# A decoder layer on eight cores: projection bias on TensorE, the rounding of h on VectorE, odd rows for the block scales, the last h in two parts

## The chip, the cores and the metric

The kernel runs on all 8 cores of one Trainium2 chip, each with its eighth of the batch; nothing is exchanged between them. The time is device microseconds of the slowest core, as a median over runs. In the profile PE is TensorE's matmuls and PEld its weight loads, DVE is VectorE, ACT is ScalarE, POOL is GpSimd, and SP is SyncE, which here issues every DMA. Lines such as L1143 are lines of the kernel before.

## What is computed

One decoder layer on x, (64, 128, 256) in float32, with a context of the same shape and 16 heads of width 16. The reference, cut to what matters:

```python
h1 = x + self_attention(layernorm(x))          # x @ W_attn + b_attn, T5 relative bias, causal softmax,
                                               # y @ W_proj + b_proj
h2 = h1 + cross_attention(layernorm(h1), ctx)  # scores / 4, key mask, softmax, @ Wo.T
out = h2 + fp4_linear(silu(fp4_linear(n, w_gate)) * fp4_linear(n, w_up), w_down)   # n = layernorm(h2), width 704

def fp4_quant_dequant(x):                      # blocks of 16 along the last axis, of activations and weights alike
    scale = max(max|x| / 6, 1e-12)
    idx = searchsorted([0.25, 0.75, 1.25, 1.75, 2.5, 3.5, 5.0], |x / scale|)
    return [0, 0.5, 1, 1.5, 2, 3, 4, 6][idx] * sign(x) * scale
```

The vector h, 704 wide, is what enters the last fp4_linear, so it is quantised once for each of a core's sequences.

## The kernel before, in words

**Stages.** A core has N = 8 sequences of 128 tokens. The work on one is cut into six stages: L (layer norm, q, k, v and row maxima of the self-attention), A (its scores, softmax, values and projection, and the next layer norm), B (cross-attention), C (its projection, the third norm, quantisation of x), D (gate and up products in four chunks of 176 columns, tanh, h) and E (quantised h, down product, store). Step t runs stage L of sequence t, A of t-1, B of t-2, C of t-3, D of t-4 and E of t-5, for t from 0 to 12; from step 5 to step 7 all six run side by side. All tensors stay on the chip; inputs and weights are loaded once, at the start.

**Order.** Each engine's program is a long list of calls written out by hand, such as `h_units(6)`, `h_constants(6)`, `exps_A0(7)`; the number is the step. An engine does them in this order and waits on semaphores. The two PSUM banks `work0` and `work1` go from use to use in the order that the table USES gives. So whatever is late on one engine holds everything behind it in that engine's list.

**Precision.** Float32 values are held as two float16 parts: ScalarE writes the leading part (`take`, L695), VectorE the remainder (`rest`, L1198), and TensorE multiplies hi by hi, hi by lo and lo by hi. For softmax probabilities ScalarE computes exp twice (L731, L734) and GpSimd subtracts (`probabilities_lo`, L430, 64 times); TensorE's product with v (`probs_times_v`, L1869) waits for that.

**Projection bias.** `bp_once` makes bp = W_proj^T b_v + b_proj once (TensorE L2149, VectorE L1450). GpSimd adds it to x for each sequence (`add_projection_bias`, L386, the calls `L_add_bias(t)`); `A_residual` waits for that and adds the projection (`token_major`, L1801, six matmuls of 256 columns) to x.

**Quantisation.** `to_units` on VectorE: the largest magnitude of each block (L1129), the scale (L1132: one `tensor_scalar` with two operations on a few columns), its reciprocal (L1135), and the product (L1137), then y is in units of its block's scale. The rounding to the grid is y + c - c with a constant c that follows |y|. For h ScalarE writes c = ROUND |y| (`magnitude`, L680), VectorE raises it to at least ROUND (`round_limit`, L1143), and GpSimd does the rest (`round_units`): L393 adds c, L396 subtracts it, L399 multiplies by the scale, the calls `round_h_0`, `round_h_1`, `round_h_2`; then TensorE transposes hq (L1897), ScalarE and VectorE take the two parts of hqT, and `down` (L1905, 18 matmuls of 256 columns) makes the output, which `store_output` (L1300) adds to the residual. The last h (t = 12) is rounded by VectorE alone (`round_last_h`, L1287 to L1291). x goes the same way with `round_constant` in place of the limit (`quantise_x`; GpSimd's `round_x_0` to `round_x_2`). The MLP weights are quantised in four batches during the first steps, GATE, UP, TAILS and DOWN (`batch_to_units`, `batch_constant`, `round_batch` on GpSimd L409 to L415, or on VectorE L1173 to L1179), and transposed in nine pieces.

**Loads.** SyncE issues all loads in one list (L304 to L333); the tensors land about in that order. The first use of `xt[:, 2:N]` is `L_moments(2)` on VectorE, that of `ctxt[:, 1:N]` is `A_ctxT(2)`, and the first scores (`scores_A01(1)`) need `rowf` and the maxima of the first sequence, `max_L0(0)` to `max_L3(0)`.

## Time and profile before

| | us |
|---|---|
| median of 3 runs | 319.86 |
| lowest and highest | 316.98, 320.73 |
| the profiled execution's own time | 316.73 |
| its span, slowest core (core 5) | 314.8 |
| spans of the eight cores | 311.5 to 314.8 |
| mean granted TensorE clock of the cores | 0.886 to 0.918 |

The span is from the first to the last instruction of a core; the execution's own time is 1.9 us longer, for what lies around it. Busy shares of an engine are averages over stages with different limits. PEclk is the TensorE clock that was granted, as a share of 2.4 GHz.

### The profile page before, as it was taken

How to read it: one execution, taken by the hardware profiler on the slowest of the kernel's cores; microseconds unless marked ns; L12 is line 12 of the kernel's file. 1: busy time of each engine (PE TensorE's matmuls, PEld its weight loads, DVE VectorE, ACT ScalarE, POOL GpSimd, SP SyncE). 2: the span in 40 equal slices, each digit the busy share in tenths (PEclk: the TensorE clock that was granted, in tenths of full speed). 3: DMA queues.
4: the chain of work that ended last, by engine and by line, in shares of the span. 5: the costliest groups of instructions: out<-in, count | busy, mean ns of one | idle time of the engine just before them, and what ended most of it. 6: DMA issues, size and time to landing. Idle time of an engine off the chain costs nothing.

```text
span 314.8 us, 7847 instructions; the slowest of 8 cores (311.5 to 314.8 us)
## 1 busy us (share of the span) xinstructions
PE 256.0 (81%) x3114; PEld 172.0 (55%) x3114; DVE 240.8 (76%) x516; ACT 164.4 (52%) x366; POOL 197.1 (63%) x239
## 2 busy tenths in 40 slices
PE   1867867867989899998899999887997987786644
PEld 1533434454567577666656676565765664464333
DVE  2789999857459858977986899498778768659582
ACT  3983832652765575757446673665364553531321
POOL 5559999986733755859377573935766283683600
PEclk9985785778999799999979999999897899689969
DMA  4998000000000000000000000000000000000000
GB/s 104 235 311 267 11 2 1 2 0 2 2 0 2 2 3 2 3 0 3 2 17 2 3 3 19 0 2 2 19 2 1 2 17 3 1 19 0 17 2 33
DMA packets 8634, 8.80 MB, mean 28 GB/s; under 512 B 979, under 2 KB 7700, under 8 KB 8598
## 3 DMA queue, kind: packets, MB, share of 16 engines
q1 hardware_dynamic: 8598, 8.30, 9.1%
q8 instruction: 25, 0.41, 0.5%
q14 instruction: 11, 0.09, 0.1%
HBM read 7.25 MB, written 1.05 MB: 26 GB/s over the span
## 4 chain that ended last, share of the span: by engine, by line
PE 38%; POOL 20%; DVE 17%; issue 9%; SPq 6%; ACT 6%; DMA 2%; POOLq 1%; DVEq 0%; ACTq 0%
POOL probs_lo L430 9%; PE gu L1888 5%; PE work L1792 5%; PE work L1801 4%; PE scoreT L1854 3%; PE pv L1869 3%; PE work L1905 3%; PE work L1780 2%; PE score L1814 2%; DMA raw_v_B<-wv_b 2%; PE score L1823 2%; SPq L298 2%; PE scoreT L1847 2%; DVE negmax_A L1233 2%; DVE negmax_B L1233 2%
## 5 line engine op out<-in xcount | busy, mean ns | idle before, releaser
L430 POOL TENSOR_TENSOR probs_lo<-probs,probs_hi 128x512 f16<-128x512 f32 x64 | 76.8, 1212 | 49.9 <-ACT probs L734 47.9
L731 ACT ACTIVATE probs_hi<-scoreT 128x512 f16<-128x512 f32 x64 | 38.3, 598 | 28.0 <-PE scoreT L1854 27.8
L734 ACT ACTIVATE probs<-scoreT 128x512 f32<-128x512 f32 x64 | 38.5, 602 | 0.1
L1888 PE MATMUL gu<-wgu,xqT 128*128 128x352 f16 x180 | 32.7, 319 | 3.6 <-DVE mlp L1227 2.2
L1905 PE MATMUL work<-wd,hqT 128*128 128x256 f16 (+1 forms) x144 | 21.2, 304 | 5.9 <-DVE hqT L1198 5.5
L1888 PEld LDWEIGHTS gu<-wgu,xqT 128*128 128x128 f16 x180 | 16.4, 99 | 13.6 <-DVE mlp L1227 4.4
L1233 DVE TENSOR_REDUCE negmax_A<-score 128x4 bf16<-128x512 f32 x32 | 21.0, 683 | 2.9 <-PE score L1823 2.7
L1233 DVE TENSOR_REDUCE negmax_B<-score 128x4 bf16<-128x512 f32 x32 | 20.7, 683 | 2.6 <-PE score L1823 2.4
L1905 PEld LDWEIGHTS work<-wd,hqT 128*128 128x128 f16 (+1 forms) x144 | 14.5, 108 | 11.7 <-DVE hqT L1198 6.0
L724 ACT ACTIVATE th<-gu 128x176 f32<-128x176 f32 x30 | 9.6, 319 | 18.3 <-PE gu L1888 18.2
L1224 DVE SCALAR_TENSOR_TENSOR th<-th,gu 128x176 f32<-128x176 f32 x30 | 10.0, 332 | 8.9 <-ACT th L724 8.3
L695 ACT ACTIVATE hqT<-work 128x256 f16<-128x256 f32 (+1 forms) x16 | 7.4, 489 | 15.3 <-PE work L1897 15.3
L1869 PE MATMUL pv<-vaug_B,probs_hi 128*128 128x17 f16 x256 | 13.4, 172 | 2.3 <-POOL probs_lo L430 2.2
L1869 PEld LDWEIGHTS pv<-vaug_B,probs_hi 128*128 128x128 f16 x256 | 11.9, 97 | 5.9 <-issue 2.8
L1854 PE MATMUL scoreT<-qm_A,khl_A 32*128 32x256 f16 x192 | 14.4, 286 | 0.0
L1869 PEld LDWEIGHTS pv<-vaug_A,probs_hi 128*128 128x128 f16 x256 | 12.4, 99 | 3.6 <-issue 1.5
L1854 PE MATMUL scoreT<-qm_B,khl_B 32*128 32x256 f16 x192 | 14.2, 284 | 0.0
L1836 PE MATMUL scoreT<-biasT,ident 128*128 128x512 f16 x32 | 13.9, 436 | 0.1
L1792 PE MATMUL work<-xnT_A,split_qk_A 128*128 128x128 f16 x192 | 14.0, 219 | 0.0
L1837 PE MATMUL scoreT<-biasT,ident 128*128 128x512 f16 x32 | 13.7, 427 | 0.0
L1869 PE MATMUL pv<-vaug_A,probs_hi 128*128 128x17 f16 x256 | 13.3, 173 | 0.4 <-POOL probs_lo L430 0.4
L393 POOL TENSOR_TENSOR mlp<-mlp 128x704 f32<-128x704 f32 x7 | 11.7, 1670 | 2.8 <-DVE mlp L1143 2.8
(231 smaller groups left out, 743.8 us busy)
## 6 DMA issues: line engine op xcount, KB each, us to landing
out<-outt SPq DMA_DIRECT2D x8, 128.0 KB, 1.7
ctxt<-ctx SPq DMA_DIRECT2D x1, 896.0 KB, 10.5
xt<-x SPq DMA_DIRECT2D x1, 768.0 KB, 10.5
mlp<-w_down SPq DMA_DIRECT2D x1, 704.0 KB, 11.7
mlp<-w_gate SPq DMA_DIRECT2D x1, 640.0 KB, 8.1
mlp<-w_up SPq DMA_DIRECT2D x1, 640.0 KB, 9.0
raw_qk_A<-wqk_a SPq DMA_DIRECT2D x1, 512.0 KB, 5.4
raw_qk_B<-wqk_b SPq DMA_DIRECT2D x1, 512.0 KB, 9.8
```

Source lines behind the costliest of these rows:

```text
L430: nc.gpsimd.tensor_tensor(probs_lo[:, u % 4, :], probs[:, u % 2, :], probs_hi[:, u % 4, :], ALU.subtract).then_inc(sem("probs_lo"), 1)
L731: nc.scalar.activation(probs_hi[:, u % 4, :], scoreT[u % 2][:, :], ACT.Exp).then_inc(sem("probs_hi"), 1)
L734: nc.scalar.activation(probs[:, u % 2, :], scoreT[u % 2][:, :], ACT.Exp).then_inc(sem("probs"), 1)
L1233: nc.vector.tensor_reduce(negmax[OF[s]][:, p, 0:HB], score[p % 2][:, :].rearrange("p (h t) -> p h t", h=HB), AX_X, ALU.max, negate=True).t ...
L1792: last = nc.tensor.matmul(bank[:, c * P:(c + 1) * P], split[OF[s], "qk"][:, wx, k, cols], src[:, sx, k, :], start=(s != "L" and k == 0 and ...
L1801: last = nc.tensor.matmul(bank[:, 0:D], src[:, sx, k, :], w[:, wx, k, :], start=(k == 0 and wx + sx == 0), stop=(k == KT - 1 and (wx, sx) ...
L1836: nc.tensor.matmul(bank[:, :], ident16[:, :], biasT[:, 0, HB * p:HB * (p + 1), :], start=True, stop=False)
L1837: nc.tensor.matmul(bank[:, :], ident16[:, :], biasT[:, 1, HB * p:HB * (p + 1), :], start=False, stop=False)
L1854: last = nc.tensor.matmul(scoreT[p % 2][:, 2 * c * P:2 * (c + 1) * P], khl[s][rows, kp, c, :], qm[s][rows, :, qp, c, :], start=False, stop ...
L1869: last = nc.tensor.matmul(pv[:, head * VW:(head + 1) * VW], pr[:, u % 4, h * P:(h + 1) * P], vaug[s][:, vx, head, :], start=(px + vx == 0) ...
L1888: last = nc.tensor.matmul(bank[:, 0:2 * CW].rearrange("p (a f) -> p a f", a=2), xqT[:, sx, k, :], wgu[:, wx, k, :, c * CW:(c + 1) * CW], s ...
L1905: last = nc.tensor.matmul(bank[:, 0:D], hqT[0:w, sx, k, :], wd[0:w, wx, k, :], start=(k == 0 and wx + sx == 0), stop=(k == FT - 1 and (wx, ...
```

## The change

**Projection bias.** `bp_once` keeps bp as two float16 parts in `bp16` (ScalarE takes the first, VectorE the second), and `A_proj` opens its bank with two matmuls of the identity with them. `L_add_bias` is gone from GpSimd's list, eight calls.

**Rounding of h.** `to_units` gives -y for h; ScalarE still writes c = ROUND |y|; VectorE does v = max(c, ROUND) + v and then v = max(c, ROUND) - v, two `scalar_tensor_tensor` of 704 columns in the place where the limit stood. GpSimd keeps only `round_h_2`. `round_h_0` and `round_h_1` are gone, seven calls each.

**Odd rows.** The input of L1132 is given as an odd number of rows (9 rows of 2 columns for x, with two columns of padding that are cleared once; 11 of 4 for h; 5 of 16 and 11 of 8 for weight batches; 3 of 11 for the first part of the last h), the output as before.

**The last h** goes in two parts, columns 0 to 527 as soon as three chunks are there, and 528 to 703 after the fourth. Each part has its own magnitudes on ScalarE and rounding on VectorE; the last `down` is issued as tiles 0 to 3 and tiles 4 and 5.

**Order.** The lists of all engines, USES and the loads are sorted anew. In the loads, w_down stays last, and `ctx[0]`, `ctx[1:N]` and `x[2:N]` now stand behind wv_b and w_up, `rowf` behind them, and the mask next to last. GpSimd hands the first two passes of TAILS to VectorE and takes the third, and hands the third pass of DOWN to VectorE. The remainder of wp_b (`weight_remainder(5)`) comes after the probabilities of step 2. The diff, cut to its core (USES and the lists are left out, but for the end of VectorE's, from step 10 on):

```diff
+ODD_ROWS = {33: 3, 16: 9, 44: 11, 80: 5, 88: 11}
+HCUT = FF // NCH * (NCH - 1)
+LAST_H = (("hq", 7, slice(0, HCUT), slice(0, HCUT // BLK), NCH - 1), ("hz", 0, slice(HCUT, FF), slice(HCUT // BLK, FF // BLK), NCH))
...
-        xamax = sb("xamax", [P, D // BLK])
-        xscale = sb("xscale", [P, D // BLK])
+        xamax = sb("xamax", [P, D // BLK + 2])
+        xscale = sb("xscale", [P, D // BLK + 2])
...
-            def to_units(name, n, v, amax, scale, inv, factor):
+            def to_units(name, n, v, amax, scale, inv, factor, sign=1.0):
...
-                nc.vector.tensor_scalar(scale[0:rows, 0:blocks], amax[0:rows, 0:blocks], 1.0 / 6.0, factor * TINY,
-                                        ALU.mult, ALU.max).then_inc(sem(f"{name}_scale"), 1)
+                odd = ODD_ROWS.get(blocks, 1)
+                cols = blocks + 2 if blocks == D // BLK else blocks
+                nc.vector.tensor_scalar(scale[0:rows, 0:cols], amax[0:rows, 0:cols].rearrange("p (a n) -> p a n", a=odd),
+                                        1.0 / 6.0, factor * TINY, ALU.mult, ALU.max).then_inc(sem(f"{name}_scale"), 1)
...
-                nc.vector.scalar_tensor_tensor(by_block(v, width), by_block(v, width), 1.0 - 2.0 ** -23,
+                nc.vector.scalar_tensor_tensor(by_block(v, width), by_block(v, width), sign * (1.0 - 2.0 ** -23),
                                                spread(inv, rows, width), ALU.mult, ALU.mult).then_inc(sem(f"{name}_y"), 1)
+
+            def round_negated(name, n, v, c):
+                dve.wait_ge(sem(f"{name}_abs"), n + 1)
+                nc.vector.scalar_tensor_tensor(v, c, ROUND, v, ALU.max, ALU.add).then_inc(sem(f"{name}_up"), 1)
+                dve.wait_ge(sem(f"{name}_up"), n + 1)
+                nc.vector.scalar_tensor_tensor(v, c, ROUND, v, ALU.max, ALU.subtract).then_inc(sem(f"{name}_round"), 1)
...
             def h_constant(b):
-                round_limit("hq", b, hc)
+                round_negated("hq", b, hh[b % 2], hc)
...
+            def last_h_to_units(part):
+                name, n, cols, blocks, chunks = LAST_H[part]
+                dve.wait_ge(sem("gu_free"), NCH * (N - 1) + chunks)
+                to_units(name, n, hh[(N - 1) % 2][:, cols], hamax[:, blocks], hscale_last[:, blocks], hinv[:, blocks], 2.0, -1.0)
+
+            def round_last_h(part):
+                name, n, cols, blocks, _ = LAST_H[part]
+                round_negated(name, n, hh[(N - 1) % 2][:, cols], hc[:, cols])
+                width = cols.stop - cols.start
+                dve.wait_ge(sem(f"{name}_round"), n + 1)
+                nc.vector.tensor_tensor(by_block(hq[:, cols], width), by_block(hh[(N - 1) % 2][:, cols], width),
+                                        spread(hscale_last[:, blocks], P, width), ALU.mult).then_inc(sem(f"{name}_done"), 1)
...
             def bp_once():
-                dve.wait_ge(sem("bp_up"), 1)
-                nc.vector.tensor_scalar(bp[:, :], gu[:, 0:D], 1.0 / WS, None, ALU.mult).then_inc(sem("bp_ready"), 1)
+                dve.wait_ge(sem("bp_hi"), 1)
+                nc.vector.tensor_tensor(bp16[:, 1, :], gu[:, 0:D], bp16[:, 0, :], ALU.subtract).then_inc(sem("bp_ready"), 1)
...
-            def token_major(t, use, w, src):
+            def token_major(t, use, w, src, bias=None):
                 bank, full = opened(t, use)
+                if bias is not None:
+                    for x in range(2):
+                        nc.tensor.matmul(bank[:, 0:D], ident16[:, :], bias[:, x, :], start=(x == 0), stop=False)
...
             def E_down(t):
                 taken(t, ("E", "hT0"))
-                taken(t, ("E", "hT1"))
-                down(t)
+                if t < STEPS - 1:
+                    taken(t, ("E", "hT1"))
+                down(t, range(FT) if t < STEPS - 1 else range(4))
+
+            def downb_once(t):
+                taken(t, ("E", "hT1"))
+                down(t, range(4, FT))
...
             D_gated_2(10)
             C_quantise(10)
             D_gated_3(10)
             h_units(10)
-            E_store(10)
             C_xqT(10)
             h_constants(10)
+            E_store(10)
             D_gated_0(11)
             D_gated_1(11)
+            E_hT1(11)
             D_gated_2(11)
+            hua_once(11)
             D_gated_3(11)
-            E_hT1(11)
-            h_units(11)
             E_hT0(11)
-            h_constants(11)
-            h_last(11)
+            hra_once(11)
+            hub_once(11)
             E_store(11)
+            hrb_once(11)
             E_hT0(12)
             E_hT1(12)
             E_store(12)
```

SyncE now issues in this order: table and bucket twice, x[0], ident, wv_a, wqk_a, parity, bp_a, bqk_a twice, bv_a, wp_a, x[1], w_gate, wqk_b, wv_b, w_up, ctx[0], ctx[1:N], x[2:N], c_row (into `rowf`), wp_b, the tails of w_gate and w_up, mask, w_down. `hua_once` and `hub_once` are `last_h_to_units(0)` and `(1)`, `hra_once` and `hrb_once` are `round_last_h(0)` and `(1)`. On VectorE `E_hT0(10)` and `E_hT1(10)` now stand ahead of `C_residual(10)`, which they followed. On ScalarE `magnitude_batch(DOWN)` now stands ahead of `exps_A0(2)` and not behind `exps_A1(2)`. On TensorE the list from step 11 on is now `D_gate_up_0`, `D_gate_up_1`, `E_hT0`, `E_hT1`, `D_gate_up_2`, `D_gate_up_3`, `E_down`, where both transposes followed `D_gate_up_3`.

## Rows read from the trace of the kernel before

**Rows 1.** Page, part 1: busy us (share of the span) and instructions of each engine.

```profile
PE 256.0 (81%) x3114; PEld 172.0 (55%) x3114; DVE 240.8 (76%) x516; ACT 164.4 (52%) x366; POOL 197.1 (63%) x239
```

**Rows 2.** Busy times of three stretches of core 5: PE, PEld, DVE, ACT, POOL, PEclk.

```profile
28.00:64.00 36.00, 26.67 (x258) 15.36 (x255) 34.45 (x44) 17.49 (x34) 35.61 (x30) 0.72 0.09 29
64.00:290.00 226.00, 201.03 (x2556) 138.41 (x2556) 172.97 (x401) 123.19 (x288) 139.38 (x175) 0.93 0.02 5
...
290.00:315.00 25.00, 12.70 (x74) 7.78 (x74) 14.12 (x29) 4.94 (x11) 5.74 (x5) 0.86 0.05 16
```

**Rows 3.** Waits of PE between 64 and 290 us: us, times, longest.

```profile
PE work L1780 <- ACT xn L675: 3.7, 1, 3.7
PE work L1897 <- DVE qm_B L1215: 3.1, 3, 2.1
PE pv L1869 <- POOL probs_lo L430: 2.6, 4, 1.0
...
PE scoreT L1839 <- ACT probs L734: 2.2, 4, 1.2
...
PE work L1905 <- DVE qm_A L1215: 0.4, 1, 0.4
```

**Rows 4.** Chain of waits, start us and us.

```profile
20.67 7.41 DMA raw_v_B<-wv_b
...
64.91 0.61 ACT xn L675
```

**Rows 5.** Groups of instructions by form.

```profile
L396 POOL TENSOR_TENSOR mlp<-mlp 128x704 f32<-128x704 f32 x7 | 11.8, 1679 | 0.2
...
L1801 PE MATMUL work<-split_p_A,attT_A 128*128 128x256 f16 x48 | 8.4, 323 | 2.4 <-DVE attT_A L1198 2.4
...
L386 POOL TENSOR_TENSOR xt<-xt,bp 128x256 f32<-128x256 f32 x8 | 6.7, 843 | 3.3 <-ACT xn L675 3.3
...
L1143 DVE TENSOR_SCALAR mlp<-mlp 128x704 f32<-128x704 f32 x8 | 6.6, 828 | 2.9 <-ACT mlp L680 2.9
```

**Rows 6.** GpSimd in order of time, 50 to 60 us.

```profile
51.38 1.26 POOL L409 TENSOR_TENSOR mlp<-mlp,wc 64x512 f32<-64x512 f32 x1
...
57.01 1.15 POOL L422 TENSOR_TENSOR split_p_B<-raw_p_B,split_p_B 128x512 f16<-128x512 f32 x1
...
58.80 2.72 POOL L430 TENSOR_TENSOR probs_lo<-probs,probs_hi 128x512 f16<-128x512 f32 x2
```

**Rows 7.** SyncE's issues in order of time.

```profile
12.89 1.47 SPq L325 DMA_DIRECT2D xt<-x  x1
...
21.29 0.47 SPq L331 DMA_DIRECT2D ctxt<-ctx  x1
```

**Rows 8.** DMA issues: count, KB, us from issue to landing.

```profile
ctxt<-ctx SPq DMA_DIRECT2D x1, 896.0 KB, 10.5
xt<-x SPq DMA_DIRECT2D x1, 768.0 KB, 10.5
```

**Rows 9.** VectorE's block scales, L1132: ns min/median/max.

```profile
L1132 DVE TENSOR_SCALAR xscale<-xamax x8: 174/363/1076, 102.7 to 287.2; 128x16 f32<-128x16 f32 x8
L1132 DVE TENSOR_SCALAR hscale<-hamax x8: 186/187/1172, 130.8 to 300.9; 128x44 f32<-128x44 f32 x8
L1132 DVE TENSOR_SCALAR wscale<-wamax x4: 202/572/2375, 17.2 to 53.2; 128x80 f32<-128x80 f32 x2, 64x32 f32<-64x32 f32 x1, 128x88 f32<-128x88 f32 x1
```

**Rows 10.** VectorE's product with the inverse scale, L1137.

```profile
L1137 DVE SCALAR_TENSOR_TENSOR mlp<-mlp,hinv x8: 891/892/1328, 131.8 to 301.6; 128x704 f32<-128x704 f32 x8
```

**Rows 11.** VectorE and TensorE in order of time, last 18 us.

```profile
297.60 0.34 DVE L1227 SCALAR_TENSOR_TENSOR mlp<-th,pv 128x176 f32<-128x176 f32 x1
...
303.15 4.13 PE L1905 MATMUL work<-wd,hqT 128*128 128x256 f16 x18 [3.94 <-DVE hqT L1198]
...
305.76 0.89 DVE L1291 TENSOR_TENSOR mlp<-mlp,hscale 128x704 f32<-128x704 f32 x1
...
312.21 0.42 DVE L1300 SCALAR_TENSOR_TENSOR outt<-work,raw_qk_B 128x256 f32<-128x256 f32 x1 [2.37 <-PE work L1905]
```

More of the change, by code:

```diff
@@ L1478, in _ @@
             batch_constant(UP)
+            batch_to_units(TAILS)
             piece_remainders(0)
-            batch_to_units(TAILS)
+            L_k(1)
             L_q(1)
-            L_k(1)
+            max_L0(1)
+            B_v(2)
+            L_moments(3)
             piece_remainders(1)
+            max_L1(1)
             divide_A(1)
-            max_L0(1)
-            max_L1(1)
+            L_v(1)
+            max_L2(1)
+            max_L3(1)
             A_ctxT(2)
-            B_v(2)
             batch_constant(TAILS)
-            max_L2(1)
-            L_moments(3)
-            L_v(1)
-            max_L3(1)
             L_xnT(2)
@@ L1496, in _ @@
             A_attT(1)
-            round_batch(TAILS, 2)
+            round_batch(TAILS, 0)
+            batch_constant(DOWN)
             piece_remainders(2)
+            round_batch(TAILS, 1)
             A_residual(1)
-            batch_constant(DOWN)
             round_batch(DOWN, 0)
-            L_moments(4)
             B_yT(2)
@@ L1601, in _ @@
             max_B3(5)
+            E_hT1(5)
             h_units(5)
@@ L1801, in token_major @@
                         last = nc.tensor.matmul(bank[:, 0:D], src[:, sx, k, :], w[:, wx, k, :],
-                                                start=(k == 0 and wx + sx == 0),
+                                                start=(bias is None and k == 0 and wx + sx == 0),
                                                 stop=(k == KT - 1 and (wx, sx) == PRODUCTS[-1]))
@@ L1898, in transpose_h, with down @@
                 last.then_inc(full, 1)
-            def down(t):
-                bank, full = opened(t, ("E", "down"))
-                for k in range(FT):
+            def down(t, tiles):
+                bank, full = opened(t, ("E", "down")) if tiles.start == 0 else (work[work_of(t, ("E", "down"))], None)
+                if full is None:
+                    full = sem(f"work{work_of(t, ('E', 'down'))}_full")
+                for k in tiles:
                     w = min(P, FF - k * P)
@@ L1907, in down @@
                                                 stop=(k == FT - 1 and (wx, sx) == PRODUCTS[-1]))
-                last.then_inc(full, 1)
+                if tiles.stop == FT:
+                    last.then_inc(full, 1)
             def bias_products(j):
```

820 lines of the change are left out of this document (400 added, 420 removed), and 24 rows, old and new, of the table USES.

## The prediction, made before any run of the change

> **What bounds the kernel now.** I read in this order: the busy shares, the stretches, the waits of TensorE, the chain, and then the rows of what the change touches. Over the whole span TensorE is busy 81%, VectorE 76%, GpSimd 63% [rows 1]; that alone says little. By stretches there are three kernels in one [rows 2]. From 28 to 64 us VectorE (34.45 of 36 us) and GpSimd (35.61 of 36) are full and TensorE runs at a granted clock of 0.72. From 64 to 290 TensorE is busy 201.0 of 226 us at 0.93, VectorE 173.0, GpSimd 139.4: TensorE bounds it, and 25.0 us of it are gaps. From 290 to the end nothing is full (TensorE 12.7 of 25): a chain of short steps for the last two h. The reader is to see in the waits of TensorE [rows 3] who makes the gaps: GpSimd's remainders 2.6 us, ScalarE's exps 2.2, one wait of 3.7 for xn, and a list of twelve lines that VectorE ends, from 3.1 down to 0.4 us. In the chain the start hangs on a load (wv_b, 7.41 us from 20.67 on) and later on GpSimd's list, until xn of stage A is made at 64.91 [rows 4]; that is the wait of 3.7.
>
> **The start, 0 to 65 us.** Removed from GpSimd ahead of the A normalisation: four bias additions of 0.84 on average [rows 5], 3.4; two passes over TAILS, of which one is 1.26 [rows 6], 2.5; the remainder of wp_b, 1.15 [rows 6], put off. That is 7.1 us of a full queue. Removed from VectorE: the block scales of the weights took up to 2.375 us where the shortest took 0.202 [rows 9]. Columns don't explain that: the x scale has 16 columns and took 0.174 to 1.076. It waits for something that isn't in its own list, and the rows of GpSimd show it in long instructions at such times. If odd rows end that, some 2.9 us go from the weights' four (my estimate: 0.2 for each of the four is left of some 3.7 us). VectorE takes two passes over TAILS for one, about even.
>
> Against this stand the loads. They land in the order of issue. ctx[1:N], issued at 21.29, landed 10.5 later, at 31.8, with 6.4 MB in before and with it; x[2:N], issued at 12.89, landed at 23.4, with 4.2 MB [rows 7, 8]. In the new order 5.2 MB stand before and with x[2:N], so on the line between these points it lands at 27.4, 4 us later. `L_moments(2)` waits for it, and behind that stand `max_L2(0)`, two remainders and `max_L3(0)`, so the first transposed scores start about 1.1 us later than now. GpSimd is busy with GATE until then, and VectorE starts UP 2.5 us later but loses the long scale of 2.375 there. So neither the 7.1 nor the 2.9 us come through whole: GpSimd would be early, but `exps_A0(2)` now stands behind `magnitude_batch(DOWN)`, which needs VectorE's pass over DOWN. I take -2.0 us at 65 us, between +1.1 (only the late load) and -6.5 (GpSimd's queue alone decides), nearer to the first since VectorE is as full as GpSimd [rows 2].
>
> **The middle, 65 to 290 us.** TensorE gets 16 matmuls of 256 columns. Eighteen such took 4.13 us at the low clock [rows 11], 0.23 each, so at the full one, twice as fast, 0.115: +1.8 us, with +3.7 as the upper end; as TensorE bounds this part, all of it counts.
>
> GpSimd loses 14 passes of 1.68 [rows 5], 23.5 us, four bias additions, 3.4, and the third pass of DOWN, some 2.6: 139 becomes 110 us. Its remainders stand behind less, so TensorE's wait for them goes (2.6, and 0.5 for hq), and half or more of the waits for exps, which wait for a remainder when two units are under way. I take -6.0 for these with what ScalarE's list loses of other waits; the ends are 0 and -9.
>
> VectorE gets two passes of 704 columns with two tensors in SBUF for each of seven h. No row shows max with add on them, but L1137 is the same kind of instruction on the same width: 0.891 us at least, 1.328 at most [rows 10], and the two-tensor pass L1291 took 0.89 [rows 11]. With 1.0 each, 14.0 us come, and the limit goes, seven of 0.828 [rows 5], 5.8. The scales of x and h took up to 1.08 and 1.17 where 0.17 and 0.19 are the floor [rows 9]; over sixteen the excess is some 3.7 us, which I count as gone. The time of L1132 in one piece per column isn't shown; the reciprocal of the same width took 0.25 and 0.43, so it lies between the floor and that, and I take the floor plus 0.03. With the third pass of DOWN, 1.6, VectorE is 6 us fuller, 179 of 226. It is at 79% then and hides most of it; a quarter on TensorE's path is +1.5 us. If the cover were gone, it is the whole 6. What is late next is VectorE: h is rounded while the maxima and the remainders stand behind it.
>
> The sorted lists may shift any wait by some tenths either way, and I give them no value. Fewer gaps also raise the granted clock: at 0.93 over 226 us the loss is some 15 us of clock, and I take 0.3 of it back. Sum: +1.8 - 6.0 + 1.5 - 0.3 = -3.0.
>
> The Trainium skill speaks against VectorE's part: by "SBUF — State Buffer", section "Who interferes with whom", a VectorE instruction with two inputs in SBUF contends with a GpSimd instruction that reads SBUF, and one of them is blocked for the other's whole length. By that each of the 14 passes could cost a whole GpSimd pass; the trace agrees only in part, since eight instructions of this kind have a median of 0.892, on their floor [rows 10]. The slow rival below is priced with their longest.
>
> **The end, 290 to 315 us.** Now the last chunk of the last h is done at 297.94, its rounding at 306.65, and the last store starts at 312.21 [rows 11]. Meanwhile `down` of the h before held TensorE for 4.13 us from 303.15 on, to 307.28, so the last transposes would not have started earlier than that even with an earlier h. In two parts, three quarters of the units are made before the last chunk (-0.7 of a pass of 0.89, and likewise for the others); the limit pass is gone; from the last rounding to the store there are 12 matmuls less in the way, as these start on tiles 0 to 3. That is worth about 3.5 us. On the other side VectorE rounds the h before (2 x 0.89 less the limit's 0.5) ahead of `D_gated_0(11)`, +1.0, and TensorE transposes ahead of chunk 2, +0.5. I take -2.0, between +0.5 and -4.
>
> **The sum.** -2.0 - 3.0 - 2.0 = -7.0 us on an own time of 316.73 (span 314.8 and 1.9 around it), so 309.7. That execution is 3.1 us under the median, 319.86; the same 7.0 off the median gives 312.9.
>
> **The rivals.** (1) The middle gives nothing: TensorE's gaps are refilled by VectorE, which ended twelve of the listed waits and gets fuller. Then +1.8 + 1.5 stand against -2.0 and -2.0: 319.2. For it: TensorE bounds this part. Against it: GpSimd's 29 us less.
> (2) The gaps close by half (-12.5) with +1.8 and -4.0 outside: 305.2. For it: every engine but TensorE has slack from 64 to 290 [rows 2]; against it: nearly every wait there is below 4 us, and each has its own cause.
> (3) The odd rows don't do what they say. Rows that touch may be taken as one run of even length, and the excess of the scales stays: 2.9 us at the start and 3.7 in the middle, half of each on the path, so 3.3 less gain: 316.2. For it: nothing in the trace has such a shape. By the Trainium skill, "Vector Engine (DVE) Microarchitecture Reference", section 5.1, the mode in which one source takes both ports needs outermost counts that are both even, or odd and equal; an odd count against an even run would shut it off, if the rows aren't merged. The spread of 0.174 to 1.076 [rows 9] fits a lock on a shared port, but doesn't show the cure.
> (4) Slower: VectorE's two passes on h are in front of what TensorE needs next, and each meets a GpSimd pass and takes 1.328 [rows 10]: 7 x (2 x 1.328 - 0.828) = 12.8 us, plus 1.8, with GpSimd's saving worth nothing, less 4.0 outside: +10.6, 330.5. It decides as soon as more than a sixth of the 12.8 us is on the path with nothing saved elsewhere; from two thirds on it is over 2%. For it: VectorE is the most frequent releaser of TensorE's waits; against it: the median of 0.892.
>
> **How the numbers follow.** Chances: forecast 0.40 (own range 310 to 316), (1) 0.22, (2) 0.20, (3) 0.08, (4) 0.10. The range reaches into (2) and over (1): 303.5 to 321, with about 0.07 below and 0.12 above. Two per cent is 6.4 us, 313.5 and 326.3, about what a measurement of this kernel tells from no change. Faster: (2) whole and a bit over half of the forecast, with little of the others: 0.48. Slower: nearly all of (4), 0.09. Same: 0.43.
>
> **What would show it.** GpSimd near 165 us of busy time, VectorE near 240, 16 more matmuls of 256 columns; L1132's successors all at 0.17 to 0.25 us (else rival 3); the new passes at 0.89 to 1.0 (else rival 4); x[2:N] landing near 27.4; xn of stage A near 63; TensorE's gaps between 65 us and the first chunk of the last h near 20 us and not 25; from the last chunk to the last store under 13 us where 14.3 stand now. The prediction is wrong if TensorE's gaps stay at 25 (rival 1) or fall to half (rival 2).

## The result, and the profile after

The changed kernel takes 323.72 us (median of 4 runs, 322.73 to 324.45) beside 318.42 for the kernel before on the same chip: a ratio of 1.017 (95% interval 1.010 to 1.024). It is slower by 1.7%, clear of no change, where 312.9 us was forecast. Its profiled execution took 322.73 us, with a span of 320.6 on core 5.

Busy time of each engine in the changed kernel:

```profile
PE 258.8 (81%) x3130; PEld 176.3 (55%) x3130; DVE 240.5 (75%) x532; ACT 164.3 (51%) x368; POOL 160.4 (50%) x215
```

Beside [rows 1], GpSimd lost 36.7 us, TensorE got 16 matmuls and 2.8 us, VectorE stayed where it was. All three are near what was forecast, and the time still rose: totals don't tell what a change is worth.

The chain that ended last, by engine:

```profile
PE 53%; DVE 23%; ACT 7%; issue 5%; DMA 4%; SPq 4%; POOL 2%; POOLq 0%; DVEq 0%; ACTq 0%
```

Before, it was PE 38%, POOL 20%, DVE 17%. GpSimd has left the chain. That is what the change was to do; VectorE and TensorE filled the place.

The three stretches (us, then PE, PEld, DVE, ACT, POOL, PEclk, DMA share, GB/s):

```profile
28.00:64.00 36.00, 24.93 (x240) 15.08 (x240) 32.01 (x50) 18.75 (x37) 27.09 (x22) 0.76 0.11 33
64.00:290.00 226.00, 199.80 (x2582) 139.01 (x2581) 171.25 (x397) 123.08 (x289) 115.26 (x158) 0.95 0.02 5
290.00:315.00 25.00, 16.04 (x84) 9.71 (x83) 19.53 (x47) 5.61 (x14) 4.19 (x6) 0.74 0.03 11
```

Against [rows 2]: VectorE (32.01 of 36 us for 34.45) and GpSimd (27.09 for 35.61) are no longer full at the start, and TensorE did less there, not more. In the middle TensorE's gaps are 26.2 us, where they were 25.0. The third row ends 5.6 us ahead of the end of this longer span; in the last 25 us of each span, on core 5, TensorE's granted clock is 0.64 where it was 0.86, and it is busy 16.1 us where it was 12.7.

TensorE's waits between 64 and 290 us, the longest lines:

```profile
PE score L1821 <- DVE negmax_B L1221: 2.7, 6, 0.9
PE gu L1895 <- DVE mlp L1215: 2.0, 5, 0.6
PE scoreT L1846 <- ACT probs L699: 1.6, 2, 1.2
PE work L1884 <- DVE negmax_B L1221: 1.6, 3, 0.9
PE pv L1876 <- POOL probs_lo L428: 1.4, 2, 1.2
```

Against [rows 3] the wait of 3.7 us for xn is down to 1.3, and that is the longest left. What is there instead are many of about 1 us or less, mostly for VectorE.

**Milestones.** The steps of this kernel repeat so exactly that they serve as a clock. I took the start of four instructions on every core: VectorE's first aggregate of stage A (mv_A), its first and its last copy of attT_B (stage B's attention, steps 3 and 10), and its last store. Means over the eight cores of one profiled execution each, with the ratio to the kernel before. The ratios leave out slow executions, in which half of the chip's cores run at a lower clock, and the profiled ones of b_odd, b_hround and b_relief are such, but each half by itself gives their third column within 0.2 us of the value here:

| kernel | first mv_A | first attT_B | to the last attT_B | from there to the last store | ratio |
|---|---|---|---|---|---|
| before | 60.8 | 91.0 | 189.3 | 30.3 | |
| changed | 62.8 | 91.4 | 193.7 | 29.8 | 1.017 |
| b_odd | 61.4 | 91.8 | 189.1 | 30.3 | 0.996 |
| b_bias | 60.8 | 90.7 | 189.4 | 30.2 | 0.995 |
| b_hround | 61.5 | 92.3 | 194.9 | 30.6 | 1.016 |
| b_three | 60.8 | 90.8 | 195.5 | 30.3 | 1.017 |
| b_late | 61.3 | 91.1 | 191.6 | 29.4 | 1.005 |
| b_relief | 61.2 | 93.0 | 188.4 | 30.3 | 0.992 |
| b_double | 61.2 | 92.1 | 190.9 | 30.5 | 1.009 |
| b_bias_split | 60.9 | 90.4 | 189.6 | 27.8 | 0.992 |
| b_loads | 62.9 | 93.0 | 189.2 | 30.4 | 1.013 |
| b_full | 61.2 | 91.1 | 192.6 | 29.1 | 1.003 |
| b_full_loads | 62.5 | 92.8 | 193.3 | 28.9 | 1.017 |
| a_loads | 64.3 | 93.3 | 194.2 | 29.5 | 1.020 |
| a_pool34 | 63.0 | 91.3 | 194.6 | 29.4 | 1.021 |
| a_undo | 63.4 | 92.2 | 204.6 | 32.3 | 1.054 |
| b_stride | 61.1 | 92.2 | 189.2 | 30.3 | 1.003 |
| b_gap | 60.9 | 90.6 | 183.6 | 30.6 | 0.987 |
| best | 60.8 | 90.3 | 183.7 | 28.6 | 0.982 |

The reader is to see first how steady the columns are: the six kernels whose middle does the same work as before, or that and the bias (before, b_odd, b_bias, b_bias_split, b_loads, b_stride), have 189.1 to 189.6. The first attT_B is less steady (90.4 to 93.0 where the start is hardly changed), so only the mv_A column tells of the start. The changed kernel loses 2.0 us at mv_A, gets 1.6 of it back by the first attT_B, loses 4.4 from there to the last and gains 0.5 at the end. The forecast had -2.0, -3.0 and -2.0, with a middle that began at 65 us: from mv_A to the last attT_B the loss is 2.8.

### The profile page after: what moved, and what is told of

Read it like the earlier page. It is cut to its first block, busy times and chain, and to the rows that moved or that the text cites. A ratio compares the mean times of both kernels' runs of the same rounds, so it can differ in the third digit from the quotient of the medians.

```text
span 320.6 us, 7860 instructions; the slowest of 8 cores (314.4 to 320.6 us)
## 1 busy us (share of the span) xinstructions
PE 258.8 (81%) x3130; PEld 176.3 (55%) x3130; DVE 240.5 (75%) x532; ACT 164.3 (51%) x368; POOL 160.4 (50%) x215
## 4 chain that ended last, share of the span: by engine, by line
PE 53%; DVE 23%; ACT 7%; issue 5%; DMA 4%; SPq 4%; POOL 2%; POOLq 0%; DVEq 0%; ACTq 0%
PE gu L1895 8%; PE work L1914 6%; PE work L1796 5%; PE work L1808 5%; PE scoreT L1861 4%; PE pv L1876 4%; DMA xt<-x 4%; PE work L1784 3%; DVE negmax_B L1221 3%; PE score L1821 3%; PE score L1830 2%; PE scoreT L1854 2%; PE scoreT L1846 2%; PE work L1904 2%; DVE negmax_A L1221 1%
## 5 line engine op out<-in xcount | busy, mean ns | idle before, releaser
L1895 PE MATMUL gu<-wgu,xqT 128*128 128x352 f16 x180 | 33.6, 325 | 2.9 <-DVE mlp L1215 2.0
L1914 PE MATMUL work<-wd,hqT 128*128 128x256 f16 (+1 forms) x144 | 22.1, 313 | 3.6 <-DVE hqT L1186 3.6
L391 POOL TENSOR_TENSOR xqy<-xqy,xc 128x256 f32<-128x256 f32 x8 | 5.8, 724 | 28.2 <-DVE xc L1140 28.2
L1796 PE MATMUL work<-xnT_A,split_qk_A 128*128 128x128 f16 x192 | 18.1, 252 | 0.0
L1796 PEld LDWEIGHTS work<-xnT_A,split_qk_A 128*128 128x128 f16 x192 | 15.4, 115 | 0.1
L366 POOL TENSOR_TENSOR veps_C<-mv_C,eps 128x1 f32<-128x1 f32 x8 | 1.5, 189 | 24.8 <-DVE mv_C L1179 24.8
## 6 DMA issues: line engine op xcount, KB each, us to landing
ctxt<-ctx SPq DMA_DIRECT2D x1, 896.0 KB, 10.3
xt<-x SPq DMA_DIRECT2D x1, 768.0 KB, 14.2
raw_qk_B<-wqk_b SPq DMA_DIRECT2D x1, 512.0 KB, 10.3
```

The lines of the kernel that those rows point to most:

```text
L1796: last = nc.tensor.matmul(bank[:, c * P:(c + 1) * P], split[OF[s], "qk"][:, wx, k, cols], src[:, sx, k, :], start=(s != "L" and k == 0 and ...
L1895: last = nc.tensor.matmul(bank[:, 0:2 * CW].rearrange("p (a f) -> p a f", a=2), xqT[:, sx, k, :], wgu[:, wx, k, :, c * CW:(c + 1) * CW], s ...
L1914: last = nc.tensor.matmul(bank[:, 0:D], hqT[0:w, sx, k, :], wd[0:w, wx, k, :], start=(k == 0 and wx + sx == 0), stop=(k == FT - 1 and (wx, ...
```

## The experiments

Kernels named b_ are built on the kernel before, those named a_ on the changed one. Line numbers are each kernel's own.

**The parts, one by one and together, on the lists and loads of before.** The first theory was that the new lists cost what the edits save; the rival was the forecast's slow one, VectorE's passes on the path.

b_three has all three edits of the work (not the split of the last h):

```diff
-                round_limit("hq", b, hc)
+                round_negated("hq", b, hh[b % 2], hc)
...
+                token_major(t, ("A", "proj"), split["A", "p"], attT["A"], bp16)
...
+                nc.vector.tensor_scalar(scale[0:rows, 0:cols], amax[0:rows, 0:cols].rearrange("p (a n) -> p a n", a=odd),
```

> The kernel before with its own order of instructions and of loads, and the three edits of the work alone: bias on TensorE, odd rows, every h rounded by DVE in two passes (the last h in one part, as before). Order theory (the new hand-written lists and loads cost more than the edits save; the traces show GpSimd standing 28.2 us for round_x_0 and 24.8 for rsqrt_C in 64:295 against 10.3 and 7.2 before): this one is faster than the kernel before, ratio 0.975 to 0.995, and certainly under the changed kernel's 1.017. Two-passes theory (DVE's longer rounding is on the path to down): ratio 1.01 to 1.03, as the changed kernel. Bias theory (16 matmuls and their columns on an engine that is 81% busy): ratio 1.005 to 1.01.

Measured: 1.0165 (1.009 to 1.024), as slow as the changed kernel, without one list or load of it. The order theory in its simple form fell.

b_hround has the first of these edits alone:

> The kernel before, with only the rounding of h changed: DVE does it for every h in two passes of two operations, GpSimd keeps the product. Order theory: ratio 0.98 to 1.00, since GpSimd loses some 20 us of passes and nothing is put ahead of its remainders. Two-passes theory: ratio 1.01 to 1.03, with TensorE's waits for hqT grown. Bias theory: 1.00 or under.

Measured: 1.0164 (1.006 to 1.027). The rounding of h alone is as dear as all three edits: its middle takes 194.9 us for 189.3.

b_bias has the second alone:

> The kernel before, with only the bias moved: 16 matmuls more, 8 additions on GpSimd less. Bias theory: ratio 1.005 to 1.01 (1.8 us of matmuls in full, nothing back). Order theory: 0.99 to 1.00. Two-passes theory says 1.00, plus or minus 0.003.

Measured: 0.9954 (0.991 to 0.9997). With the 16 matmuls and without GpSimd's eight additions the middle is 0.1 us longer; the two were not tried apart.

b_odd has the third alone:

> The kernel before, with only the odd rows: each scale is read in rows of odd length. The trace must show the 128x18 scale at 0.17 to 0.25 in all runs. Freed are some 4 us on DVE in all; if what sets the time in the middle is not DVE's small operations, ratio 0.997 to 1.003; if DVE stands on the chain with them, 0.985 to 0.995.

Measured: 0.9964 (0.991 to 1.002). The scales of x in it:

```profile
L1137 DVE TENSOR_SCALAR xscale<-xamax x8: 176/366/1078, 101.0 to 283.7; 128x18 f32<-128x18 f32 x8
```

That is [rows 9] again: 1.078 us where 1.076 was. The odd rows did nothing. Nor did they for the weights: the longest of their scales takes 2.38 us on core 5 in both kernels, beside a GpSimd pass over weights that begins just ahead of it and takes 2.37. In order of time, VectorE and then GpSimd on that core:

```profile
100.95 1.06 DVE L1137 TENSOR_SCALAR xscale<-xamax 128x18 f32<-128x18 f32 x1
...
100.82 2.27 POOL L431 TENSOR_TENSOR probs_lo<-probs,probs_hi 128x512 f16<-128x512 f32 x2 [5.03 <-ACT probs L735]
```

The first remainder begins 0.13 us ahead of the scale, and the scale ends about when that remainder does.

**What the relief is worth, and what VectorE's time costs.** b_relief takes GpSimd's two passes away for seven h and puts nothing in their place:

```diff
-            round_h_0(5)
-            round_h_1(5)
...
-                    pool.wait_ge(sem(f"{name}_round"), n + 1)
+                    pool.wait_ge(sem("hq_c" if name == "hq" else f"{name}_round"), n + 1)
```

> The kernel before, with GpSimd's two passes over h left out for the seven h that it rounds (14 passes of 128x704, some 23 us of GpSimd), and nothing put in their place: those h stay unrounded. It prices the relief alone. VectorE theory (what sets the pace in the middle is VectorE's own row of work, and GpSimd is only rarely late): ratio 0.995 to 1.002. GpSimd theory (the forecast's: GpSimd's remainders are late and the relief is worth 6 us or more): ratio 0.97 to 0.985.

Measured: 0.9923 (0.987 to 0.997). The relief is worth 0.8%, some 2.5 us (0.9 to 4.0), between the two theories.

b_double does VectorE's limit pass twice:

```diff
+                if b < N - 1:
+                    dve.wait_ge(sem("hq_abs"), b + 1)
+                    nc.vector.tensor_scalar(hc, hc, ROUND, None, ALU.max).then_inc(sem("hq_c_first"), 1)
+                    dve.wait_ge(sem("hq_c_first"), b + 1)
```

> The kernel before, GpSimd's rounding of h untouched, and VectorE's one pass that limits c done twice for the first seven h (the second changes nothing in the result): some 1.0 us more of VectorE for each, 7 us in all. It prices the addition alone. VectorE theory: ratio 1.012 to 1.025, each us of VectorE in full. GpSimd theory: 1.000 to 1.008. Theory of the operations' kind (two inputs from SBUF, held up by GpSimd): under 1.01, since the doubled pass has one input.

Measured: 1.0090 (1.005 to 1.013). The limit passes by form, of the kernel with the doubled pass, on core 5:

```profile
L1283 DVE TENSOR_SCALAR mlp<-mlp 128x704 f32<-128x704 f32 x7 | 6.1, 868 | 2.6 <-ACT mlp L680 2.6
L1143 DVE TENSOR_SCALAR mlp<-mlp 128x704 f32<-128x704 f32 x8 | 5.4, 669 | 0.5 <-ACT mlp L680 0.3
```

and the rounding passes of b_hround, on the same core:

```profile
L1131 DVE SCALAR_TENSOR_TENSOR mlp<-mlp 128x704 f32<-128x704 f32 x8 | 9.1, 1138 | 0.3
L1129 DVE SCALAR_TENSOR_TENSOR mlp<-mlp 128x704 f32<-128x704 f32 x8 | 8.9, 1117 | 2.4 <-ACT mlp L666 2.4
```

The doubled pass adds 11.5 - 6.6 = 4.9 us of VectorE [rows 5] and costs 0.9%, 2.9 us (1.5 to 4.3): 0.6 for each. b_hround adds 18.0 - 6.6 - 1.8 (two passes of the last h that went, 0.89 each) = 9.6 us. At 0.6 that is 5.7, less 2.5 of relief makes +3.2; measured are +5.2 (2.0 to 8.5), which would be 0.8 for each. So a us of VectorE at this place costs 0.6 to 0.8 us, with 0.3 as the lower end of the intervals, and the forecast's quarter is below that.

**The place in the list.** b_late is b_three with VectorE's rounding moved in five steps, such as:

```diff
-            h_constants(5)
             A_attT(5)
+            h_constants(5)
```

> The three edits on the order of before (1.0165 as it stood), with one thing moved: in VectorE's list the rounding of h stands behind the copy of attT_A (steps 5, 7 and 8), behind divide_B (step 4) and behind the copy of xqT (step 6), not ahead of them. If the two passes cost because something that TensorE waits for stands behind them, the intervals between attT_B of one step and of the next lose some 1 us each from the fifth on, and the ratio falls to 1.000 to 1.010. If what costs is only VectorE's added time, wherever it stands, it stays at 1.013 to 1.020.

Measured: 1.0052 (1.002 to 1.008), 1.1% less than b_three from five lines moved, at the same work; the two intervals don't meet. TensorE's waits for attT_A between 64 and 290 us on core 5, in b_three:

```profile
PE work L1783 <- DVE attT_A L1184: 5.1, 4, 2.0
```

and in b_late:

```profile
PE work L1783 <- DVE attT_A L1184: 2.2, 2, 1.3
```

What stood in front of that copy in b_three:

```profile
162.92 1.70 DVE L1122 SCALAR_TENSOR_TENSOR mlp<-mlp 128x704 f32<-128x704 f32 x1
164.65 1.19 DVE L1124 SCALAR_TENSOR_TENSOR mlp<-mlp 128x704 f32<-128x704 f32 x1
165.77 0.41 DVE L1184 SCALAR_TENSOR_TENSOR attT_A<-work,attT_A 128x256 f16<-128x256 f32 x1
```

Two passes of 1.70 and 1.19 us, both over their floor of 0.89, and TensorE's projection waits for the copy behind them.

**The end.** b_bias_split is b_bias with the last h in two parts. The end of VectorE's list in it:

```diff
+            hua_once(11)
             D_gated_3(11)
             E_hT1(11)
-            h_units(11)
             E_hT0(11)
-            h_constants(11)
-            h_last(11)
+            hra_once(11)
+            hub_once(11)
             E_store(11)
+            hrb_once(11)
```

> The kernel before with the bias on TensorE (0.9954 alone) and the last h in two parts, 528 columns and 176, every other h rounded by GpSimd as before. If the end pays as forecast (2 us or more from last attT_B to last store, which took 30.3 us in the mean of the cores, before and with the bias alone): ratio 0.985 to 0.992. If the saving goes under in the small operations that the split doubles, or in the clock: 0.993 to 0.998, and the end takes 29.5 us or more.

Measured: 0.9922 (0.988 to 0.997), with the end at 27.8 us for 30.2. The split pays 2.4 us, as forecast.

**The loads.** b_loads has the changed kernel's order of loads alone:

```diff
-            sp.dma_start(xt[:, 2:N, :], x[2:N].rearrange("b p d -> p b d")).then_inc(sem("x_in"), 16)
...
+            sp.dma_start(ctxt[:, 1:N, :], ctx[1:N].rearrange("b p d -> p b d")).then_inc(sem("ctx_in"), 16)
+            sp.dma_start(xt[:, 2:N, :], x[2:N].rearrange("b p d -> p b d")).then_inc(sem("x_in"), 16)
+            sp.dma_start(rowf[:, :, :], c_row).then_inc(sem("row_in"), 16)
```

> The kernel before with the order of loads of the changed kernel alone (tables and x[0] ahead of ident, weight 4 and the batch of w_up earlier, x[2:N] and the masks late). If the start loses by the late x[2:N], the first attT_B comes later than 91.0 us, and the ratio is 1.003 to 1.010; if the loads are neutral for this order of work, 0.998 to 1.002; if the bigger loads ahead pay as forecast (2 us at the start), 0.990 to 0.996.

Measured: 1.0126 (1.007 to 1.019), the first mv_A at 62.9 us. TensorE's second longest wait up to 64 us in it, where the kernel before has 1.5 us:

```profile
PE work L1877 <- DVE negmax_A L1233: 5.8, 1, 5.8
```

Who made VectorE late stands in the order of time, ScalarE and then VectorE on core 5:

```profile
29.80 0.63 ACT L836 ACTIVATE row<-rowf 128x512 bf16<-128x512 f32 x1 [5.44 <-DMA rowf<-c_row]
...
30.73 0.42 DVE L1198 SCALAR_TENSOR_TENSOR khl_B<-work,khl_B 128x256 f16<-128x256 f32 x1 [4.38 <-ACT khl_B L695]
31.08 0.42 DVE L1189 BATCH_NORM_STATS2 stats_L<-xt 128x6 f32<-128x256 f32 x1
```

ScalarE stands 5.44 us for `rowf`, which is now issued behind x[2:N]; its part of khl_B stands behind that, VectorE stands 4.38 us for khl_B, and TensorE stands for the maxima behind it in VectorE's list. VectorE first uses x[2:N] at 31.08 us for 25.70 before, but it doesn't wait for it: x[2:N] was issued at 14.80 and landed 14.3 us later, at 29.1. So it is `rowf` that costs here, on every core of this execution (waits of 3.8 to 5.4 us). No run moved `rowf` alone.

Of the changed kernel, the issues of that time (start, us) and the first use of x[2:N]:

```profile
14.34 3.97 SPq L330 DMA_DIRECT2D xt<-x  x1
18.35 2.35 SPq L331 DMA_DIRECT2D rowf<-c_row  x1
```

```profile
28.56 0.43 DVE L1177 BATCH_NORM_STATS2 stats_L<-xt 128x6 f32<-128x256 f32 x1 [1.19 <-DMA xt<-x]
```

It landed 14.2 us after 14.34, at 28.5, where the forecast had 27.4. Here VectorE does wait for it, 1.2 us. ScalarE's list has `rowf` behind khl_B and the parts of wv_b, and on this core it doesn't wait for it.

**Lists by loads.** Three kernels with the same work make a square with the changed one (which engine does which pass over the weights is counted to the lists). b_full is b_late with the last h in two parts, as above; b_full_loads has the loads of b_loads on it; a_loads is the changed kernel with the diff of b_loads turned round:

> All the work of the changed kernel (bias on TensorE, odd rows, every h rounded by VectorE, the last h in two parts) on the lists and loads of the kernel before, with VectorE's rounding placed as in b_late. If the parts add up: 1.0052 of b_late less the 2.5 us that the split took off the end, so 0.995 to 0.999. If the work itself is dear and b_late's place only hid it by chance: 1.005 or more.

> b_full with the changed kernel's order of loads. If the loads cost in any order of work what they cost alone (first attT_B 2.0 us later, the whole of it kept to the end, 1.0126): b_full plus 0.006 to 0.012, so 1.002 to 1.010. If they only hurt the bias on GpSimd or another part of before that the work of the changed kernel no longer has: b_full plus 0.000 to 0.003. What is left between this one and the changed kernel (1.0167) is the price of its hand-written lists.

> The changed kernel with the order of loads of the kernel before. Loads theory: the ratio falls from 1.0167 to between 1.005 and 1.011 (the first mv_A back from 62.8 us to 61). Lists theory: it stays at 1.013 to 1.020, since these lists took 4.4 us more than before from the first attT_B to the last; only if the loads are all of it would it come under 1.003.

| | loads of before | loads of the change |
|---|---|---|
| lists of before, rounding moved as in b_late | 1.0034 (0.998 to 1.009) | 1.0171 (1.008 to 1.026) |
| lists of the change | 1.0201 (1.010 to 1.030) | 1.0167 (1.010 to 1.024) |

Each of the two alone costs 1.4 to 1.7%, and both together no more than one. On the lists of before the new loads cost 1.4%: in b_full_loads ScalarE waits 5.1 us for `rowf` on core 5, as in b_loads. On the loads of before the new lists cost 1.7%, 5.3 us, and those two intervals just don't meet. On the new lists the new loads cost nothing (1.0167 for 1.0201); the first mv_A even comes 1.5 us earlier with them. So the parts don't add, and what the changed kernel loses at equal work it loses with its lists.

b_full itself missed its forecast of 0.995 to 0.999: beside b_late its middle is 1.0 us longer and its end only 0.3 us shorter, so the split of the last h, worth 2.4 us on b_bias, didn't show there.

a_pool34 is the changed kernel with GpSimd's lists of steps 3 and 4 as before (`rsqrt_C` and `round_x_0` behind the remainders):

```diff
-            rsqrt_C(3)
             remainder_A2(3)
             remainder_A3(3)
-            round_x_0(3)
+            rsqrt_C(3)
             remainder_B0(3)
...
```

> The changed kernel with GpSimd's list in steps 3 and 4 as it was before: the root of C's variance and the first pass over x behind the remainders. In the changed kernel the intervals from the third to the fourth and from the fourth to the fifth step (attT_B to attT_B) are 26.5 and 24.2 us on the cores that lose no clock, against 24.1 and 22.9 before, and no h is rounded there yet. If GpSimd's waiting at the head of its list is what costs them, they come back to 24.1 to 25.3 and 22.9 to 23.6 and the ratio to the kernel before falls to 1.005 to 1.012; if it is the order on the other engines, they stay, or grow by 0.5 us, and the ratio stays at 1.015 to 1.022.

Measured: 1.0212 (1.013 to 1.029), and both intervals as they were (26.6 and 24.2 us). GpSimd's waiting at the head of its list isn't the cause of their length. In hindsight the intervals also hold other work in the two kernels (`scores_A23(3)` moved into the first), so they were no measure of a loss.

a_undo is the changed kernel with the rounding of the first seven h put back on GpSimd:

```diff
-                round_negated("hq", b, hh[b % 2], hc)
+                round_limit("hq", b, hc)
...
+            round_h_0(5)
+            round_h_1(5)
             round_h_2(5)
```

> The changed kernel with its own lists and loads, the bias on TensorE and the last h in two parts, and only the rounding of the first seven h put back: one pass on VectorE, the two passes on GpSimd ahead of its product. VectorE theory: ratio to the kernel before 0.990 to 1.003. Order theory (the lists are to blame): 1.01 to 1.03, worse than the changed kernel if its lists leave no room for the passes on GpSimd.

Measured: 1.0536 (1.046 to 1.061). In these lists the same edit that costs 1.6% on the lists of before is worth 3.6%: a_undo puts both passes directly ahead of `round_h_2`, where the lists of before spread them between the remainders. Whether that place or the rest of the lists makes the difference was not tried. Whether an edit pays can't be told apart from the list that it stands in.

**Why the odd rows don't act.** b_stride writes the scales to every second column; b_stride2 does that with the maxima too:

```diff
-        xscale = sb("xscale", [P, D // BLK])
+        xscale = sb("xscale", [P, D // BLK, 2])[:, :, 0]
```

> The kernel before, with the scales of x and h written to every second element, odd rows not used. The odd rows alone left the long scales as they were (1.06 us while GpSimd's remainder runs), against the forecast. If what makes the scale wait for GpSimd is that its output lies in one run, all 16 scales take 0.17 to 0.25 us here, and the time gets a ratio of 0.990 to 0.997; if it is not, some still take over 1.0 us, and the ratio is 0.998 to 1.002.

> The kernel before with maxima and scales both in every second element, so that neither end of the operation that makes the scales lies in one run. Odd rows on the input alone and a stride on the output alone left the longest x scale at 1.06 us. If the hold-up by GpSimd needs input or output in one run, all scales take 0.17 to 0.25 us now; if VectorE is held up whatever the layout, the longest is again over 1.0 us and the mean of the eight x scales 0.49 us.

b_stride measured 1.0028 (0.998 to 1.008), b_stride2 was only profiled; the longest x scale was 1.07 to 1.08 us in both. So I asked for rows that don't touch, in b_gap:

```diff
-        xamax = sb("xamax", [P, D // BLK])
+        xamax = sb("xamax", [P, 9, 3])
-        hamax = sb("hamax", [P, FF // BLK])
+        hamax = sb("hamax", [P, FF // BLK // 4, 5])
...
+                    nc.vector.tensor_scalar(scale[:, 0:(a + extra) * k], amax[:, 0:a + extra, 0:k],
+                                            1.0 / 6.0, factor * TINY, ALU.mult, ALU.max).then_inc(sem(f"{name}_scale"), 1)
```

> The kernel before, with the maxima of x and h in rows that don't touch (for x 8 rows of 2 and a cleared ninth at a pitch of 3 columns, for h 11 rows of 4 at a pitch of 5) and the scales in one run, as before. If the odd rows failed only because rows that touch count as one run, every scale of x and h takes 0.17 to 0.25 us now, some 3.7 us go from VectorE, and the ratio is 0.990 to 0.998. If VectorE is held up whatever the layout, the longest x scale is again over 1.0 us, the mean of the eight 0.49 us, and the ratio 0.998 to 1.003.

Measured: 0.9874 (0.982 to 0.993). The scales on core 5:

```profile
L1137 DVE TENSOR_SCALAR xscale<-xamax x8: 172/172/173, 100.9 to 278.4; 128x18 f32<-128x18 f32 x8
L1137 DVE TENSOR_SCALAR hscale<-hamax x8: 198/199/199, 127.4 to 292.1; 128x44 f32<-128x44 f32 x8
```

and the place that was held up in b_odd:

```profile
100.87 0.17 DVE L1137 TENSOR_SCALAR xscale<-xamax 128x18 f32<-128x18 f32 x1
...
100.73 2.45 POOL L431 TENSOR_TENSOR probs_lo<-probs,probs_hi 128x512 f16<-128x512 f32 x2 [5.02 <-ACT probs L735]
```

The same instruction 0.14 us after the same remainder, and 0.17 us long. The middle falls from 189.3 to 183.6 us. That is more than the 3.7 us of the scales; the granted clock between 64 and 290 us rose with it, from 0.93 to 0.97 on core 5. By the Trainium skill, "Vector Engine (DVE) Microarchitecture Reference", section 5.1, a one-source operation uses both ports where the outermost counts are both even, or odd and equal; 9 rows against a run of 18 is neither. The trace agrees once the rows have a gap (0.17 us in all eight, five of them beside a running remainder of GpSimd); rows that touch behaved like one run of the same columns (up to 1.078).

**Together.** best is b_bias_split with the diff of b_gap, so the bias, the split and the gap on the order, the loads and GpSimd's rounding of before (the two parts of the last h keep their maxima in one run):

> The kernel before with three things: the bias on TensorE, the last h in two parts, and the maxima of x and h in rows that don't touch. Order, loads and the rounding of the first seven h by GpSimd are those of before. b_bias_split gave 0.9922 and b_gap 0.9874; if the two add up, 0.980 (0.976 to 0.985), some 312 us. If the gap's gain comes from waits that the other two had already taken away, 0.985 to 0.989.

Measured: 312.64 us, 0.9821 (0.975 to 0.989), faster than both kernels. Within the interval the parts add up (0.9922 x 0.9874 = 0.980).

## Why the prediction was wrong

**The engines' totals** were near (GpSimd 160 for 165, VectorE 240.5 for 240), and GpSimd left the chain. The failures are in what a us on each engine is worth, and in what the order is worth.

**The lists, at nothing.** "The sorted lists may shift any wait by some tenths either way, and I give them no value": this term failed by 5.3 us. At equal work and with the loads of before, the new lists measure 1.0201 where the lists of before, with five lines moved, measure 1.0034. Even on those lists the same work gains nothing (0.998 to 1.009) where -7.0 us was forecast; that is the middle's part, below.

**The start, -2.0.** Measured +2.0 at the first mv_A, and xn of stage A at 66.7 us on core 5 for the 63 of the forecast. The late x[2:N] landed near where it was said (28.5 for 27.4). The step that failed is "the first transposed scores start about 1.1 us later": they start at 31.91 us on core 5, where it was 29.62, and with the loads of before, x[2:N] in time, the new lists still have them at 32.17. So most of this comes with the lists, not with the late x. On the lists of before it is another load, `rowf`, that costs 2.1 us at mv_A; the forecast priced only x[2:N]. That GpSimd's relief gives nothing here is shown for the bias alone (b_bias: 60.8, as before). The other gain named there, the short weight scales, came only in part: the four take 3.1 us in the changed kernel, 3.7 before, where 0.8 was forecast.

**The middle, -3.0.** Measured +4.4 between the two attT_B, +2.8 counted from mv_A. By its terms:
- bias, +1.8: the matmuls are there, but together with the eight additions that GpSimd no longer does they add 0.1 us to the middle, and the part as a whole is worth -0.5% (b_bias).
- GpSimd's relief, -6.0: mis-sized. The 14 passes, the larger part of it, are worth 2.5 us in all (b_relief).
- VectorE's passes, +1.5: the step that failed most at the work itself. "It is at 79% then and hides most of it; a quarter on TensorE's path" was an average over the stretch. b_double and b_hround show 0.6 to 0.8 of each us on the path, and b_late shows why: an engine that is 79% busy still has the copy that TensorE needs behind the pass. The size of the passes was near in the changed kernel (0.951 and 1.012 for 1.0), and 1.12 to 1.14 on the lists of before.
- The 3.7 us of excess in the scales, "which I count as gone": about the right size, wrong cause. b_odd shows that the odd rows did nothing. In the changed kernel the x scales are short for another reason. Its row of them on core 5, and GpSimd's idle time ahead of the first pass over x and of C's variance, which were 10.3 and 7.2 us before:

```profile
L1113 DVE TENSOR_SCALAR xscale<-xamax x8: 176/176/178, 100.9 to 291.8; 128x18 f32<-128x18 f32 x8
```

```profile
L391 POOL TENSOR_TENSOR xqy<-xqy,xc 128x256 f32<-128x256 f32 x8 | 5.8, 724 | 28.2 <-DVE xc L1140 28.2
...
L366 POOL TENSOR_TENSOR veps_C<-mv_C,eps 128x1 f32<-128x1 f32 x8 | 1.5, 189 | 24.8 <-DVE mv_C L1179 24.8
```

GpSimd now stands still while VectorE makes the scales of x: on core 5 no GpSimd instruction runs beside any of the eight. Before, every x scale over 0.18 us had a GpSimd remainder running beside it. That this is what shortened them was not tried alone. The sign that the forecast named ("all at 0.17 to 0.25 us, else rival 3") came true for x and proved nothing; one scale of h at 0.537 and one of the weights at 1.476 us were the hint.

The clock, -0.3: it rose on core 5 from 0.93 to 0.95 in this stretch; no run prices it alone.

**The end, -2.0.** The part behind the last chunk of h came as said: to the last store it takes 11.0 us in the mean of the cores, 14.5 before, and 13 was the bound. b_bias_split shortens the whole end by 2.4 us. In the changed kernel only 0.5 is left. The step that was mis-sized is what stands ahead of the last chunk ("+1.0" for VectorE's rounding of the h before and "+0.5" for TensorE's transposes): the four last chunks, with transposes, `down` and the first part's units between them, take 6.3 us from the first to the last for 3.3, which is +3.0. In b_bias_split they take 5.3, and 10.2 from the last chunk to the last store. TensorE's clock in the last 25 us is 0.64 or 0.80 on the cores of the changed kernel, 0.86 on most before.

**The rivals.** What happened is rival 3 in its mechanism (0.08: rows that touch behave as one run) and, on the lists of before, rival 4 in its mechanism at about half of its price (0.10: the passes stand before what TensorE needs next; b_hround +5.2 us for +10.6). Rival 1's sign came true as well: TensorE's gaps stayed, at 26.2 us, and are mostly ended by VectorE. What took the total out of the range, past rival 1's 319.2, is what no rival had, the lists. On the lists of before, with the passes in their old place, the middle alone would have done it too (b_three).

**What stays open.** Which lines of the changed lists lose the 5.3 us; they differ in many places on five engines. The largest loss between two attT_B is from step 6 to step 7: 29.7 us on every core, 26.6 before and 26.7 in b_full, which does the same work. In the last 25 us b_bias_split, with the order of before, has a clock of 0.86 or 0.92, so the work of the split alone doesn't lower it; what in the order does was not tried.

## What to carry to other kernels

- In hand-ordered in-order lists, a longer pass is paid by what stands right behind it, not by the engine's mean share: find the next copy that TensorE waits for and put the pass behind that. Five moved lines were worth 1.1%.
- Price a swap between two engines by two kernels, one with the relief alone and one with the addition alone. Here -2.5 us stood against 0.6 to 0.8 us per us added.
- Give a reordering a price and a run of its own: here the new order, put at nothing, cost 5.3 us at equal work.
- When an engine is late behind a load, follow it wait by wait to the tensor: in b_loads VectorE's late use of x[2:N] came from ScalarE's wait for `rowf`.
- When a short VectorE operation varies from 0.17 to 1.08 us, look at GpSimd in that place, and check a cure in the old order of work: a new order can hide that it did nothing.

## What the runs showed of the hardware

- A `tensor_scalar` on 16 to 18 float32 columns, 0.17 us long when nothing runs beside it, took up to 1.08 us when a GpSimd remainder began just before it, with the input in one run, in 9 touching rows of 2, or with a stride of two on output or on both. With 9 rows of 2 at a pitch of 3 against an output in one run it takes 0.172 us beside the same GpSimd instruction. By the Trainium skill, "SBUF — State Buffer", section "Who interferes with whom", a VectorE instruction with at most one input in SBUF and outside the two-port modes does not contend with GpSimd; the trace agrees (0.17 us in all eight, five of them with a remainder running).
- The shape costs next to nothing: 44 columns take 0.199 us in rows of 4, 0.186 in one run undisturbed. Some 3.7 us of VectorE's time were worth 4.0 us of the kernel's (2.2 to 5.8).
